# A decoder layer on one core: router's turned tiles kept for the shared groups, rows in a ring of four, initial keys in their own block, another order at the seam

### Which function is being tuned?

```python
x = x + self_attention(layernorm(x))   # 16 heads of 16; each token sees a window of 64
x = x + cross_attention(layernorm(x))  # 16 heads of 64; 77 context keys, width 192
x = x + ffn(layernorm(x))

def self_attention(x):                 # k and v are padded in front with 63 given rows
    q, k, v = x @ Wq.T, x @ Wk.T, x @ Wv.T
    scores = einsum('blhd,blwhd->blwh', q, windows(k_pad)) * 16 ** -0.5
    return einsum('blwh,blwhd->blhd', softmax(scores, axis=w), windows(v_pad)) @ Wo.T

def ffn(x):
    shared = gelu(x @ w1 + b1) @ w2 + b2            # 256 -> 1024 -> 256
    p, e = top_k(softmax(x @ router_w + router_b), 2)
    p = p / (sum(p) + 1e-9)
    return shared + sum_k p_k * expert[e_k](x)      # 8 experts, each gelu MLP 256 -> 1024 -> 256
```

### Which lines change?

1. **Initial keys.** K gets a fifth block. The initial keys are written into block 4 once, in the preparation, by the two copies that used to fill `kinit`. A tile whose number divides by TB reads blocks 0 and 4. `first_keys` and its semaphore go.
2. **Values before transposes.** In the even iterations of self attention `values(i // 2, 0)` stands ahead of `transposed(n - 2)` at s = 0.
3. **Seam order.** The projection and the addition of the last tile leave the self attention sweep: PE issues `projected_out(NT - 1)` behind the second of three score blocks of cross iteration 3, VectorE `added(NT - 1)` behind that iteration's second maximum. ScalarE does `early_high(1)` and `of` (`evens`) before all ten exponentials of the second and third bank. VectorE's reciprocal for tile 0 and its layer norm for tile 2 move into cross iteration 3, behind the first maximum, and `early_low(1)` comes a little earlier.
4. **Store.** ScalarE copies each tile's `x3t` (the turned rows for the router) into `turned3`, one place for each tile, in stage 5 of cross attention. The shared groups' `gxh` and `gxl` are made from there; `group_transposes` (8 times 4 transposes on PE) goes, and with it the group's PSUM bank. `gxl`'s subtraction so reads two operands in SBUF, where one was in PSUM.
5. **Ring.** XN3 has RING = 4 places instead of 16, and four semaphores for its scatters. ScalarE's copy into a place waits for the two scatters of four tiles before. ScalarE's cross iterations are all written out instead of looped, as the place is a constant.
6. Places of `xn2` and `cT` move, VectorE's wait for POOL's iotas goes from before cross iteration 3 to iteration 6, SyncE's first `keys_in` waits for the preparation instead of `first_keys`.

```diff
-    kinit = reg.place("kinit", [3 * PR, PAIRS, W], F32R)
-    K = idle.place("K", [3 * PR, PAIRS, 4, HB], F32R)
+    K = idle.place("K", [3 * PR, PAIRS, 5, HB], F32R)
-    XN3 = reg.place("XN3", [P, NT, D], F32)
+    turned3 = reg.place("turned3", [P, NT, DC, P], F32)
+    XN3 = reg.place("XN3", [P, RING, D], F32)
...
         (SyncE, after the clearing)
-        sp.wait_ge(scattered, 16 * 2 * NT)
+        for r in range(RING):
+            sp.wait_ge(scattered[r], 16 * 2 * NT // RING)
...
         (POOL, cross, on[7])
-                                            XN3[:, t, :], None).then_inc(scattered, 16)
+                                            XN3[:, t % RING, :], None).then_inc(scattered[t % RING], 16)
...
         (PE, scores)
-                if t % TB == 0:
-                    pe.wait_ge(a_k0, t // TB + 1)
-                    blocks = K[:, p, 1:3, :] if q else K[:, p, 0:4:3, :]
+                    prev = 4 if t % TB == 0 else 3
+                    blocks = K[:, p, 1:3, :] if q else K[:, p, 0:prev + 1:prev, :]
...
         (PE, self_attention)
+                if has_values and s == 0:
+                    values(i // 2, 0)
                 if 0 <= n - 2 < 4 * NT:
                     transposed(n - 2)
...
-                if has_values and s == 0:
-                    values(i // 2, 0)
-                if s == 1 and is_tile(t - 2):
+                if s == 1 and is_tile(t - 2) and t - 2 < NT - 1:
                     projected_out(t - 2)
...
         (PE, cross, after block k of the scores)
+                    if type(i) is int and i == EARLY and k == 1:
+                        projected_out(NT - 1)
...
         (PE)
-            group_transposes(g + 1)
             group_down(g)
...
         (ACT, self_attention)
             if i == NT + 1:
-                first_exponentials(1)
+                early_high(1, cross_x)
...
             if is_tile(t - 1):
                 evens(t - 1)
             if i == NT + 1:
+                first_exponentials(1)
                 first_exponentials(2)
-                early_high(1, cross_x)
...
         (ACT, cross, on[6])
-                copy(XN3[:, bass.ds(i - 6, 1), :].rearrange("p t d -> p (t d)"), XN3c[:, :]).then_inc(c["x3c"], 1)
+                if i - 6 >= RING:
+                    act.wait_ge(scattered[(i - 6) % RING], 32 * ((i - 6) // RING))
+                copy(XN3[:, (i - 6) % RING, :], XN3c[:, :]).then_inc(c["x3c"], 1)
...
         (ACT, end of cross)
+            if on[5]:
+                act.wait_ge(c["x3"], C + i - 4)
+                copy(turned3[:, i - 5, :, :], x3t[:, :, :]).then_inc(c["x3k"], 1)

         def group(g):
-            act.wait_ge(h["xT"], g + 1)
-            copy(gxh[:, :, :].rearrange("p c n -> p (c n)"), turned_bank(g)).then_inc(h["xh"], 1)
+            act.wait_ge(c["x3k"], C + GT * (g + 1))
+            if g:
+                act.wait_ge(h["up"], 4 * g)
+            copy(gxh[:, :, :].rearrange("p c (m n) -> p m c n", m=GT), turned3[:, GT * g:GT * (g + 1), :, :]).then_inc(h["xh"], 1)
...
         (DVE)
-            if not odd and is_tile(i) and i % TB == 0:
-                first_keys(i)
...
         def split_group(g):
             dve.wait_ge(h["xh"], g + 1)
-            less_high(gxl[:, :, :].rearrange("p c n -> p (c n)"), turned_bank(g), gxh[:, :, :].rearrange("p c n -> p (c n)")).then_inc(h["xl"], 1)
+            less_high(gxl[:, :, :].rearrange("p c (m n) -> p m c n", m=GT), turned3[:, GT * g:GT * (g + 1), :, :],
+                      gxh[:, :, :].rearrange("p c (m n) -> p m c n", m=GT)).then_inc(h["xl"], 1)
...
         (DVE, cross)
             peak(0)
+            if i == EARLY:
+                first_inverse_sums()
...
             peak(1)
+            if i == EARLY:
+                last_tile_added()
```

### What did one profiled run look like?

The page is one execution under the profiler, slowest core; times in us unless marked ns, Lnnn a source line. Parts: engine busy times, 40 slices in busy tenths (PEclk is TensorE's granted clock), DMA queues, the critical chain, the costliest instruction groups (busy, mean ns, idle before and its releaser), DMA issues.

```text
span 732.6 us, 17453 instructions
## 1 busy us (share of the span) xinstructions
PE 683.6 (93%) x5652; PEld 642.6 (88%) x5652; DVE 414.4 (57%) x1035; ACT 433.1 (59%) x1621; POOL 391.1 (53%) x394
## 2 busy tenths in 40 slices
PE   8998999899979988999997899999999999997987
PEld 8887788788759888999887899999999999997887
DVE  5766777677755778999955323332333323234644
ACT  4447778687876866777743654545363545443452
POOL 8215666566755548777747929995392000035530
PEclk9999999999998999999999999999999999999999
DMA  9466544444408970000411534555151111113320
GB/s 275 121 200 181 135 134 130 119 127 121 128 1 312 384 274 29 29 22 29 145 53 58 164 138 116 201 181 166 43 174 54 46 44 44 43 62 97 107 81 30
DMA packets 95187, 87.86 MB, mean 120 GB/s; under 512 B 31899, under 2 KB 86901, under 8 KB 95125
## 3 DMA queue, kind: packets, MB, share of 16 engines
q1 hardware_dynamic: 85749, 60.86, 27.3%
q0 software_dynamic: 7776, 26.09, 10.8%
q10 hardware_dynamic: 1600, 0.15, 0.2%
HBM read 49.84 MB, written 37.22 MB: 119 GB/s over the span
## 4 chain that ended last, share of the span: by engine, by line
PE 65%; DVE 13%; issue 6%; SPq 5%; POOL 3%; ACT 2%; DMA 1%; another core or an unknown queue 1%; DVEq 0%; POOLq 0%; ACTq 0%
PE PQ L278 14%; PE PQ L280 14%; PE PQ L279 14%; SPq L428 4%; PE PQ L907 4%; PE PQ L848 3%; PE PQ L895 2%; PE PQ L923 2%; PE PQ L828 2%; PE PQ L1106 2%; DVE hot L1825 2%; PE PQ L1108 2%; PE PQ L1107 2%; POOL prob L566 2%; PE PQ L888 2%
## 5 line engine op out<-in xcount | busy, mean ns | idle before, releaser
L1491 DVE TENSOR_TENSOR htl<-PQ,hth 128x512 fp32r<-128x512 f32 x112 | 74.6, 689 | 140.4 <-ACT hth L1210 130.6
L1452 ACT ACTIVATE PQ<-PQ,b_all 128x256 f32<-128x256 f32 x160 | 65.1, 444 | 114.7 <-PE PQ L280 110.3
L278 PE MATMUL PQ<-wts,hth 128*128 128x256 f32 x448 | 128.4, 287 | 4.2 <-issue 3.0
L280 PE MATMUL PQ<-wts,htl 128*128 128x256 f32 x448 | 127.2, 284 | 1.6 <-issue 1.6
L279 PE MATMUL PQ<-wts,hth 128*128 128x256 f32 x448 | 126.5, 282 | 1.2 <-issue 1.1
L566 POOL TENSOR_TENSOR prob<-prob,rden 128x512 f32<-128x512 f32 x64 | 67.2, 1049 | 54.5 <-DVE rden L1622 52.8
L1375 ACT ACTIVATE prob<-PQ,negm 128x77 f32<-128x77 f32 x240 | 74.6, 365 | 35.4 <-DVE negm L1790 35.4
L1289 ACT ACTIVATE prob<-PQ,negm 128x128 f32<-128x128 f32 x256 | 90.9, 386 | 4.8 <-DVE negm L1616 2.6
L278 PE MATMUL PQ<-fxh,wts 128*128 128x256 f32 x320 | 90.6, 283 | 1.6 <-DVE fxl L1491 1.6
L278 PEld LDWEIGHTS PQ<-wts,hth 128*128 128x128 f32 x448 | 85.3, 190 | 6.6 <-issue 6.1
L280 PE MATMUL PQ<-fxh,wts 128*128 128x256 f32 x320 | 90.6, 283 | 0.0
(11 more groups left out here) (242 smaller groups left out, 2004.4 us busy)
## 6 DMA issues: line engine op xcount, KB each, us to landing
slots<-zeros SPq DMA_DIRECT2D x16, 1024.0 KB, 10.3
raw<-in_L_ffn_exp_w_dram POOLq DMA_DIRECT2D x16, 1024.0 KB, 5.9
Q<-turned_q SPq DMA_DIRECT2D x96, 64.0 KB, 2.4
K<-turned_k SPq DMA_DIRECT2D x48, 128.0 KB, 2.5
xf_sb<-slots SPq DMA_DIRECT2D x22, 256.0 KB, 2.6
slots<-y_sb SPq DMA_DIRECT2D x20, 256.0 KB, 2.1
turned_q<-flat_q SPq DMA_DIRECT2D x32, 128.0 KB, 2.4
turned_k<-flat_k SPq DMA_DIRECT2D x8, 512.0 KB, 3.2
```

Of the source, the lines that this page charges most:

```text
L278: pe.matmul(o, lh, rh, start=start, stop=False)
L280: return pe.matmul(o, ll, rh, start=False, stop=stop)
L1452: nc.scalar.activation(half, half, ACT.Gelu, bias=b1_all[:, at:at + 1]).then_inc(f["act"], 1)
L1491: return dve.tensor_tensor(o, whole, high.bitcast(F32), ALU.subtract)
```

### How fast was the old version?

| | |
|---|---|
| median of 3 runs | 738.21 us (733.72 to 739.32) |
| the profiled execution | 734.35 us, span 732.6 us |
| TensorE's mean granted clock | 0.988 |
| busy, share of the span | PE 683.6 us, 93%; ACT 59%; DVE 57%; POOL 53% |
| self attention's sweep | about 50 to 220 us |
| cross attention | about 220 to 400 us |
| experts' loop | about 410 to 645 us |
| last stage (shared groups 2 to 7) | to 732.6 us |

### What was expected?

PE, or what it waits for, bounds the kernel; up to 271 us, x1 plus the clearing. Terms 4.0 + 0.8 - 0.5 + 0.4 + 0.9 = 5.6 us off the 738.21 median give 732.6, range 725.5 to 738.5.

### What happened to the run time?

Faster: a run takes 0.63% less time than it did.

The changed kernel takes 731.71 us (median of 6 runs, 730.74 to 732.73), the kernel before 737.07 (6 runs, 733.72 to 739.32): ratio 0.9937, 95% interval 0.9911 to 0.9963. The medians are 5.4 us apart, and the interval stands for 2.7 to 6.6. The forecast was 732.6 and a gain of 5.6. The size is right. What it is made of is not: a rival to which I gave 0.22 came true and cost 5 us, and a stretch that I had called untouched gave 4 back. That these two nearly cancel is luck.

A forecast was written before the change was run, and what follows sets the result against it.

The forecast's parts named there:

- a rival to which I gave 0.22: Shared group 2: VectorE's two-SBUF-input subtraction for gxl gets stuck behind POOL's; net -1.6, so 736.6 us; chance 0.22.
- a stretch that I had called untouched: The experts' loop: said to be PE alone and not touched by the edits, so no term in the sum.
- Self attention, 4.0: Self attention: 1.3 us for tile 8's wait, 1.5 for its low clock, 1.2 for values before transposes; together 4.0.
- 2.8 forecast: Self attention, tile 8: initial keys in a block save 1.3 us of PE's wait and 1.5 of low clock.
- 1.2 forecast: Self attention, even iterations: values fill PE's wait before the transposes; 0.4 us for three of six pairs, between 0 and 3.6.
- PE's loop alone: Self attention: rival that only PE's loop limits it, each of six pairs gaining 0.6 us; 728.9 us; chance 0.15.
- The seam, 0.8: Between self and cross attention: ScalarE's earlier `of` brings x1 0.8 us forward, between 0 and 1.8; earlier cross attention worth nothing.
- Restart at the low clock, -0.5: Cross attention after POOL's longer wait for the clearing: PE may resume at low clock, costing 0 to 1.5 us, taken -0.5.
- The store's copy: Cross attention: ScalarE's extra copy per tile, 0.5 us, covered by 2.27 of idle time; 10 x 0.5 without that cover.
- the slow rival: Cross iterations: ScalarE's unrolled code stalls up to 3.61 us in each of ten; 750.6 us, or 741.6 for half; chance 0.07.
- Group 2's subtraction: Shared group 2: stall would cost 3.2 us plus 0.8 low clock; argued against because VectorE coming 0.2 earlier avoids it.
- The transposes, 0.4 and 0.9: Dropped PE transposes, eight blocks of 0.44 us: block 2 saves 0.4, two of five in the last stage save 0.9.

The follow-up runs named there:

- before_fx448: Kernel before with only the buffer block holding fxh and fxl placed 448 bytes further on, no instruction changed: 731.00 us, ratio 0.9934.
- before_again: Kernel before, unchanged, profiled once more: 738.34 us in one run.
- after_fx576: Changed kernel with the block holding fxh and fxl 576 bytes further on, exactly where it lay before the change: 735.88 us, ratio 0.9997.
- layout_256: Changed kernel with only buffers moved: gxh and gxl 64 bytes on, hth 192, htl 128, xf_sb to y_sb and the routing's tables 256: 729.11 us, ratio 0.9908.
- final: Changed kernel with 8 clearing writes ahead of the wait for x1, group 2's split read from PSUM, and layout_256's buffer places: 717.40 us, ratio 0.9755.
- final_xth: final with xth and xtl placed 192 bytes further on: 715.23 us, ratio 0.9725.

### Why was the prediction right in its number and not in its steps?

- **Self attention, 4.0.** By the landmarks 4.2 (tile 0 to tile 15: +0.78 to -3.41). From tile 2's scores to tile 15's the three profiles of the kernel before's code took 130.3 to 130.6, the eight with both edits 125.1 to 126.9. The keys' block gave 2.6 to 3.3 (2.8 forecast), the order of the values the rest, 0.7 by the experiment and within the spread (1.2 forecast). In the changed kernel's trace four of the six odd tiles are 0.4 shorter, tile 13 0.3 and tile 5 0.15, and a part is lost in front of tile 4, where the keys landed later. Right. *PE's loop alone* is out: TensorE stands longer in front of the first scores of tiles with no engine named (3.8 us in four places, before 2.5 in three), as the keys' transfers have it.
- **The seam, 0.8.** 0.6, and by another way. I had it from `of`; that came 1.0 earlier, but the two blocks of scores ate all of it, and the 0.6 are the half clock of six matmuls, which before_fx448 was spared in the old order. That nothing else comes of it, since POOL waits for the clearing, is shown from both sides: POOL's wait went to 10.04 (10 forecast), undoing the order leaves `gxl` of group 2 where it was, and issuing the writes earlier took 8.6 us away.
- **Restart at the low clock, -0.5.** In the two first traces 1.1 is lost between the scatters of the first and the third tile. But that is the one execution of the kernel before, 17.3 us; before_again and before_fx448 took 19.0 and 19.1 there, with the low clock at 274 to 282, and the seven profiles in which POOL waits about 10 us took 17.9 to 19.1. So no cost of this change is shown, and the sum used a term that belongs to the spread.
- **ScalarE.** The store's copy took 0.43 and is covered; ScalarE's longest waits from 225 to 390 us are still for VectorE's `negm` (25.5 us, 30.0 before). The unrolled iterations did not stall, so the slow rival is out. The Trainium skill (Runtime: NRT & Kernel Launch, Instruction fetch mechanics) has it so for sequential code.
- **Group 2's subtraction.** This step failed: "Against it: VectorE need only come 0.2 us earlier". ScalarE's `gxh`, POOL's cast and POOL's subtraction moved together: VectorE waited 1.54 us for `gxh` before and 1.57 now, and POOL began ahead of it in every one of the eight profiles that read the store, by 0.14 to 0.39 us. I had treated that lead as a matter of luck, and it held each time; what starts both chains together was not looked for. The price was 4.9 us by the landmarks (2.7 of standing, 2.2 of low clock) and 5.2 by the experiment, not 4.0. The rule of the Trainium skill (SBUF — State Buffer, Who interferes with whom) to which I gave 0.22 agrees with the trace: 4.72 beside a POOL subtraction of 4.53 with two SBUF inputs, 0.69 with one.
- **The experts.** "The experts' loop is PE alone and isn't touched": this was the other step that failed. The code wasn't touched, its operands were moved, and that gave 4.0 us in the traces; with the block moved back, in after_fx576, no gain is left that can be told (ratio 0.9997).
- **The transposes, 0.4 and 0.9.** In the last stage the end gained 1.2 (-0.37 to -1.6), all of it in one place: between the first and the second copy to `gxh` there, where ScalarE's stand with no named releaser was 3.61 us and is 2.64. From the second copy to the fifth both kernels take the same time (672.91 to 713.20, 671.26 to 711.77), although three blocks of 0.44 are gone: `gxh`'s new place makes each group's 48 matmuls of up slower, 48 x 4.8 ns = 0.23 us (113.9 to 118.7 ns), and TensorE's wait in front of the down products grew (0.76, now 0.95). So the store's own gain at the end is hidden in this pair. It shows where gxh is put back to the distance it had: from `fxh` behind the last unit to the end 86.3 to 86.9 us in layout_256, final and final_xth, against 89.0 to 90.1 in the three profiles of the kernel before's code (in the former hth moved along).

Summed in the profiles: -3.4 (self attention, with the later start) -0.6 +1.2 (to the third scatter) +1.5 (to group 2; low clock at 362 to 366, again where the shown execution of the kernel before had none) +4.9 (the stall, to the second unit) -4.0 (the units) -1.2 = -1.6. In medians the kernel before adds its own low clocks, and it is -5.4. The forecast's 5.6 took neither the 4.9 nor the 4.0 into its sum.

### What carries over to other kernels?

A diff that moves buffers can change the pace of every instruction that reads them: compare the addresses of the operands of the hottest loop in both versions before calling it untouched, and when a loop's period changes without its code, move the buffers back as a test. When an operand moves from PSUM to SBUF, look for the long GpSimd instruction that runs at that moment, and take the row that shows both as the likeliest case; here the two kept their order in eight of eight profiles. A wait that swallows a gain (here the clearing) is best looked at for whether its work could begin sooner.

### What did the runs show of the hardware?

- The pace of TensorE's split fp32 matmuls with 256 moving columns changed when only buffers were moved. For fxh and gxh against wts, by the distance in bytes modulo 256 (moving less stationary): 192 gave 113.6 to 114.4 ns as the median of a kernel's rows (fxh at two places, gxh at two), 64 gave 117.7, 128 118.6 to 118.7, 0 119.8 to 120.0. These are medians: at 192 a block of 48 matmuls runs at one of two paces, about 113.7 or about 117.8, in the kernel before too (five late groups of gxh at 113.7 to 114.9, one at 117.7). In before_fx448 gxh's median is 116.3, and in final fxh's is 117.9, with down faster instead. It does not carry over to the projections (118 at 192) or to the down product, which took 5.68 and 5.83 us a unit in different programs with the same places. So something besides the distance counts. What it is stays open.
- A VectorE subtraction that takes 0.68 to 0.69 us took 4.71 to 4.93 us in eight of eight profiles when both its inputs lay in SBUF and POOL's 4.5 us subtraction had begun 0.14 to 0.39 us before it.
- TensorE ran at 1.2 GHz until about 417 and 277 us after it had stood 3.75 and 6.44 us, which is 7 and 5 us past its return, and stayed at 2.4 after it had stood 0.38. Equal idle time does not always bring it: at the seam TensorE stood 3.63 us in the kernel before and the next matmuls ran at half clock, in before_fx448 it stood 3.62 and they ran at the full one, which fell 1.5 us later. In the kernel before such stretches come in some executions and not in others, with a difference of 2.9 us at the end of cross attention between two profiles of the same program.
